# Reversing the order of the images within a turn of the token stage

### What does this kernel compute?

```python
def _forward(im, ...):                       # token stage, two layers (L = 2), D = 128, 8 heads of 64
    x = einsum('bchpwq,dcpq->bhwd', patches, conv_w).reshape(b, 256, 128) + conv_b
    for i in range(2):
        q, k, v = split(_ln(x, ln1_g[i], ln1_b[i]) @ qkv_w[i], 3)
        q = softmax(q, axis=-1) * scale
        k = softmax(k, axis=-2)              # over the tokens
        ctx = einsum('bhnd,bhne->bhde', k, v)
        x = x + einsum('bhnd,bhde->bhne', q, ctx) @ out_w[i] + out_b[i]
        hdn = gelu(_ln(x, ln2_g[i], ln2_b[i]) @ ff1_w[i] + ff1_b[i])
        x = x + hdn @ ff2_w[i] + ff2_b[i]
    return _ln(x, lnf_g, lnf_b) @ head_w + head_b
...
h = _L0_tok_ref(x, ...)                      # [4, 256, 192]
h = concatenate([h, txt], axis=1)            # [4, 384, 192], 1536 tokens
h = h + _L0_attn_ref(_layernorm(h), ...)     # 12 heads, over all 1536 tokens
h = h + _L0_ffn_ref(_layernorm(h), ...)      # 16 experts, 4 per token
```

### What does the change do?

Within each turn the steps that are neither N, PT, PP nor S0 to S2 are now listed in reverse: the image that came in last stands first. N, PT, PP and S0 to S2 of the turn stand ahead of them, in the order that they had among themselves. For example turn 7 was C of image 0, W of 1, K of 2, B of 3, and is now B of 3, K of 2, W of 1, C of 0. Which step falls in which turn is as it was.

```diff
     lanes = [(len(LANE) - 5 + i, TEXT_LANE, None, (6 * i + 2, 6 * i + 5)) for i in range(2)]
     lanes += [(b, LANE if b else FIRST_LANE, b, (3 * b, 3 * b + 1)) for b in range(NB)]
-    return [(*lane[slot - start], b, tiles) for slot in range(len(LANE) + NB - 1)
-            for start, lane, b, tiles in lanes if 0 <= slot - start < len(lane)]
+    order = []
+    for slot in range(len(LANE) + NB - 1):
+        now = [(*lane[slot - start], b, tiles) for start, lane, b, tiles in lanes if 0 <= slot - start < len(lane)]
+        first = [job for job in now if job[0] in ("N", "PT", "PP", "S0", "S1", "S2")]
+        order += first + [job for job in reversed(now) if job not in first]
+    return order
```

### What does the profiler show before the change?

One profiled execution on the slowest core, in us unless ns is written; L12 is line 12 of the kernel. 1 busy time (PEld: TensorE's weight loads), 2 busy tenths in 40 slices (PEclk: granted clock), 3 DMA queues, 4 the chain that ended last, 5 costly groups with the idle time before them and its releaser, 6 DMA issues.

```text
span 776.5 us, 15394 instructions
## 1 busy us (share of the span) xinstructions
PE 688.4 (89%) x4250; PEld 412.2 (53%) x4251; DVE 434.3 (56%) x1275; ACT 390.0 (50%) x784; POOL 345.4 (44%) x401
## 2 busy tenths in 40 slices
PE   4988898987967999999999995699999999999990
PEld 4876785676631222222222224377777777777760
DVE  0237767765662576677777644455555555555550
ACT  0323447533216989998999980233443433343330
POOL 3112232223230355555555445256666666666662
PEclk9999999999988999999999996699999999999996
DMA  8999990000024122222222200322332233233324
GB/s 334 400 313 315 327 311 23 1 1 1 28 69 129 42 85 103 63 83 103 63 83 104 105 24 28 105 48 45 51 53 51 44 53 53 44 51 53 50 29 76
DMA packets 34052, 76.60 MB, mean 99 GB/s; under 512 B 4335, under 2 KB 28240, under 8 KB 31584
## 3 DMA queue, kind: packets, MB, share of 16 engines
q1 hardware_dynamic: 20772, 62.38, 25.8%
q0 software_dynamic: 11696, 12.61, 8.8%
q10 hardware_dynamic: 1552, 1.18, 0.5%
HBM read 59.49 MB, written 40.11 MB: 128 GB/s over the span
## 4 chain that ended last, share of the span: by engine, by line
PE 74%; DVE 10%; POOL 5%; ACT 4%; issue 3%; DMA 2%; SPq 0%; ACTq 0%; DVEq 0%; POOLq 0%
PE ps L816 13%; PE ps L947 11%; PE ps L948 11%; PE ps L803 9%; PE ps L966 8%; PE ps L657 3%; PE ps L957 3%; ACT mid L1074 2%; POOL rstd L444 2%; DVE stat L1166 2%; DVE mid L1174 2%; PE ps L733 1%; PE ps L630 1%; ACT big L1036 1%; PE ps L648 1%
## 5 line engine op out<-in xcount | busy, mean ns | idle before, releaser
L1074 ACT ACTIVATE mid<-ps 128x1536 f32<-128x1536 f32 x144 | 200.3, 1457 | 27.1 <-PE ps L803 27.1
L816 PE MATMUL ps<-mid 128*32 128x384 f32 x1152 | 124.4, 505 | 4.3 <-POOL mid L492 3.0
L567 POOL TENSOR_TENSOR mid<-mid 128x384 f32<-128x384 f32 x63 | 62.3, 989 | 98.1 <-PE ps L957 78.2
L947 PE MATMUL ps<-big,mid 128*128 x252 | 103.6, 492 | 0.8 <-ACT mid L1101 0.5
L948 PE MATMUL ps<-big,mid 65*128 x252 | 102.6, 488 | 0.0
L803 PE MATMUL ps<-mid 52*128 52x512 f16 x432 | 87.4, 386 | 6.7 <-ACT mid L1074 6.0
L966 PEld LDWEIGHTS ps<-big,mid 128*128 128x128 f32 x378 | 64.6, 189 | 18.4 <-issue 2.0
L966 PE MATMUL ps<-big,mid 128*128 x378 | 71.9, 326 | 1.5 <-DVE mid L1510 1.5
L1502 DVE TENSOR_SCALAR mid<-ps 128x384 f32<-128x384 f32 x63 | 35.1, 558 | 67.7 <-PE ps L948 67.7
L1116 ACT ACTIVATE mid<-ps,mid 128x192 f32<-128x192 f32 x63 | 26.6, 422 | 84.3 <-PE ps L966 81.5
L518 POOL DMA_INDIRECT expert_in<-t_row,slot_u x48 | 47.9, 998 | 46.1 <-DVE slot_u L1392 35.1
(11 more groups left out here) (222 smaller groups left out, 1182.7 us busy)
## 6 DMA issues: line engine op xcount, KB each, us to landing
expert_in<-expert_in SPq DMA_DIRECT2D x16, 1358.5 KB, 36.5
mid<-expert_in SPq DMA_DIRECT2D x63, 104.5 KB, 2.2
big<-patches SPq DMA_DIRECT2D x3, 2048.0 KB, 21.4
big<-w_a SPq DMA_DIRECT2D x4, 1536.0 KB
big<-w SPq DMA_DIRECT2D x4, 1152.0 KB
big<-w_b SPq DMA_DIRECT2D x4, 780.0 KB
big<-patches SPq DMA_DIRECT2D x4, 512.0 KB, 7.7
expert_in<-zero_rows SPq DMA_DIRECT2D x1, 1567.5 KB, 12.1
```

Of the source, the lines that this page charges most:

```text
L567: nc.gpsimd.tensor_tensor(actv[r], prod[r], sig[r], ALU.mult).then_inc(actv_ready, 1)
L816: last = nc.tensor.matmul(oacc[32 * g:32 * g + 32, 0:QW], vhead[par][:, kb, :], probs[kb % 3][:, g * QW:(g + 1) * QW], start=(kb == 0), st ...
L947: nc.tensor.matmul(o, xtT[r][:, 0:P], w1a_sb[:, bass.ds(ex * 768 + half * FF, FF)], start=True, stop=False)
L1074: nc.scalar.activation(probs[kb % 3], SETS[kb % 2], ACT.Exp, scale=0.5).then_inc(probs_ready, 1)
```

### How fast was the old version?

| | before |
|---|---|
| median of 3 runs | 779.93 us |
| the profiled execution's own time | 778.25 us |
| its span | 776.5 us |
| TensorE matmul (PE) busy | 688.4 us (89%) |
| TensorE weight load (PEld) busy | 412.2 us (53%) |
| VectorE (DVE) busy | 434.3 us (56%) |
| ScalarE (ACT) busy | 390.0 us (50%) |
| GpSimd (POOL) busy | 345.4 us (44%) |
| PE busy from 0 to 240 us | 194.51 us |
| DVE busy from 0 to 240 us | 136.83 us |
| waits of PE in step T for ScalarE's copies of v, 0 to 205 us | 5.2 us in 5 |
| waits of PE in step B for VectorE's copies of q, 0 to 205 us | 5.6 us in 6 |

### What happened to the run time?

Change in run time: +1.5%.

With the change the kernel takes 792.07 us (median of 10 runs, 788.83 to 798.68), against 779.93 us before (10 runs, 778.97 to 785.09). The ratio is 1.0147, with a 95% interval of 1.0117 to 1.0178: 11.5 us slower (0.0147 of 780 us). The ratio is formed from all runs, so it differs a little from that of the two medians, which lie 12.1 us apart.

A forecast was written before the change was run, and what follows sets the result against it. It took TensorE's short waits in the token stage, whose end moves the kernel's end one for one, as what counts. Terms of -5 (T), +6 (B) and +3 (near the end) gave +4 us, so 784 us, between 775 and 791.

The forecast's parts named there:

- What bounds it: Token stage: TensorE is busy mostly; only its short waits for VectorE and ScalarE can be won or lost.
- the end of the token stage moves the end of the kernel one for one: Attention starts when the last projection is done, so any shift there shifts the kernel's end equally.
- The gain from T no longer standing where it waits: Token stage, T behind the first norm or an A: about 8 us of waits, 3 coming back, 5 us gained.
- The loss in B: B right behind another image's A waits for VectorE's last q tile and Q's sums: 3 us a layer, 6 in all.
- The loss at the end: Near the end PT directly follows its H; TensorE waits for the norm, then VectorE for PT and D2: 3 us.
- the sum: Whole kernel: -5 us for T, +6 for B, +3 near the end, giving +4 us.
- the time could end at 792 us: Slower case: every B of both layers stalls 2 us more and VectorE's norms chain with TensorE; about 792 us.

### Why was the prediction wrong?

The main cause of the measured 11.5 us: the reversed order puts, on three in-order engines at once, a step right behind the one whose leftovers it must wait for. This happens in two places. B, the transposes of k and q, stands right behind A, the k, v and q matmuls of another image; with ScalarE and VectorE alone told to serve B first, and nothing else changed, 6.9 of the 11.5 us were gone (784.60 us). PP, the last projection, stands right behind H, the head of another image; with H alone moved to the head of its turn, 6.2 us were gone (785.45 us). With both mended the reversed kernel took 777.50 us, 2.7 us less than the kernel before by the ratio. This need not be what the reversal by itself brings, as the early copies leave B 1.0 us less waiting than it had in the old order.

Of the engines' order the Trainium skill says, in "PSUM — Partial Sum Buffer", section "Engine vs sequencer instructions", that the queues of ScalarE, VectorE and GpSimd are strictly first in, first out, and that TensorE's matmuls keep program order. The trace agrees: ScalarE's copy for B ran at 64.17 us, although the transposes that it copies had ended by 62.6 us, because an exponential that waited for VectorE stood ahead of it.

Point by point:

- What bounds it, and that the end of the token stage moves the end of the kernel one for one: right. The first attention matmul came 11.7 us later, the span grew by 11.8 us.
- The gain from T no longer standing where it waits, put at 5 us, with 3 of 8 us of waits coming back: right in kind, too large. The waits ahead of T fell by 6.4 us (10.4 to 4.0), but 3.9 us came back ahead of the convs and the D2 that took T's place: 2.5 us for patches and 1.4 us for VectorE to read A's q. The first T no longer waits 3.26 us, yet the second conv, now in its place, waits 1.89 us for its patches and starts at 19.28 us instead of 19.62. TensorE was 3.8 us ahead after turn 3, of which 1.6 us are luck of the clock: the last conv ran partly at 1.2 GHz before (8.94 us, granted clock 0.50 from 52 to 54 us) and not after (7.38 us).
- The loss in B, which would wait for VectorE to finish A and the sums of Q, put at 6 us: right in mechanism and size. The waits ahead of B's transposes grew by 6.3 us (10.5 to 16.8), and the early copies took 6.9 us off. What the prediction did not see is that ScalarE's copy of k is late too, behind A's exponentials of q: the second k transpose waits 1.78 us for it, and the q transpose only the remaining 0.46 us for VectorE, whose copy still ends last.
- The loss at the end, put at 3 us: the step that failed. It looked at PT, the transpose of H's normed rows, and left out the PP of other rows that stands between H and that PT and needs one of the two banks that H fills. VectorE empties them only after the norm of D2, so TensorE waited 2.44 us twice for VectorE to read H, while the waits ahead of PT stayed under 1 us in all. The waits ahead of PP grew from 3.1 to 7.7 us. Moving H alone to the head of its turn took 6.2 us off (785.45 us); moving H alone to the end of its turn in the old order cost 4.3 us (784.24 us).
- The clock was not in the sum. Behind several of the new waits TensorE ran at 1.2 instead of 2.4 GHz; a stretch of A matmuls then took 3.57 us instead of 1.89. Up to 222 us there were four such stretches after and three before, and the last PP took 1.2 us longer, together some 3 of the 11.7 us by which the attention began later. The Trainium skill, "TensorE: Matmul & The Clock Gate", section "HAM oscillation — how this bites in real kernels", tells of a kernel whose wait for DMA between bursts of matmuls brings the lower clock back each time. The trace agrees in part: here waits of 1.78 to 2.44 us for ScalarE and VectorE stood ahead of three of the stretches, but an equal wait of 2.44 us at 208.36 us brought no lower clock.

Put together, what the runs measured is -2.7 + 6.9 + 6.2 = 10.4 us, against 11.5 us; the clock's share is inside these figures, as each was measured on whole kernels. The prediction also said that the time could end at 792 us, if every B stalled 2 us more and VectorE's norms then fell into one chain with TensorE in each turn. That the number came out is luck: of the four B's of layer 0 two took longer, by 1.6 and 1.8 us, and the chain of TensorE and VectorE through the norm of D2 shows in the two turns with H at their end.

### What carries over to other kernels?

When several items run through one list of steps on in-order engines, the distance between two steps of the same item says little: look at which step of another item stands directly ahead on each engine, and whether it leaves a bank or an engine occupied that the next one needs. Put a step that fills a shared bank as far as possible from the next user of that bank, and price a new wait of TensorE with the slower clock that may follow it (1.7 us a stretch here). If a better order for the main engine makes a neighbour late, the neighbour's own list can be given another order: here two changed positions, one on ScalarE and one on VectorE, took 6.9 us off.

### What did the runs show of the hardware that was not expected?

The same wait did not always bring the lower clock. In the reversed kernel the PP behind a wait of 2.44 us, at 208.36 us, ran at full speed (0.88 us a pair), and the PP behind an equal wait, at 217.40 us, did not (1.46 us). With B's copies early on ScalarE and VectorE (784.60 us), the PP steps behind waits of 2.28, 2.44 and 2.44 us all fell to the lower clock, two of them after a first pair at full speed:

```profile
187.29 0.88 PE L786 MATMUL ps<-mid 128*128 128x384 f32 x2 [2.28 <-DVE mid L1310]
...
188.99 1.48 PE L786 MATMUL ps<-mid 128*128 128x384 f32 x2
...
200.85 0.88 PE L786 MATMUL ps<-mid 128*128 128x384 f32 x2 [2.44 <-DVE h_res L1317]
...
202.46 1.49 PE L786 MATMUL ps<-mid 128*128 128x384 f32 x2
...
212.63 1.62 PE L786 MATMUL ps<-mid 128*128 128x384 f32 x2 [2.44 <-DVE h_res L1317]
```

So a saving ahead of a wait can be partly lost behind it. With turns 12 to 17 back in the old order (790.03 us), the profiled execution was 3.3 us ahead after turn 20, and then ran at the lower clock behind all three waits of PP. The spread of the reversed kernel (788.83 to 798.68 us) may come from this: its slowest run had a mean granted clock of 0.941, its fastest 0.950. That was not tested further. What decides whether the clock falls behind a given wait stays open.
